# Audio tower: the values of two attention heads mixed together, in two column groups

**Profiler page.** One profiled execution on the slowest core, in us unless ns is written; L12 is line 12 of the kernel. 1 busy time (PEld: TensorE's weight loads), 2 busy tenths in 40 slices (PEclk: granted clock), 3 DMA queues, 4 the chain that ended last, 5 costly groups with the idle time before them and its releaser, 6 DMA issues.

```text
span 2780.6 us, 42285 instructions
## 1 busy us (share of the span) xinstructions
PE 2440.7 (88%) x14639; PEld 1758.8 (63%) x14639; DVE 1262.2 (45%) x3754; ACT 1185.7 (43%) x3056; POOL 770.7 (28%) x936
## 2 busy tenths in 40 slices
PE   3798999999899998999985999968999999998682
PEld 3456565565655556555563888846888888887572
DVE  2445555555455555455543111113545444554554
ACT  0163544546355463554622333314554454554341
POOL 0001020210302012020211111135555466454473
PEclk9898999999999899999986999977999999998897
DMA  6484000000000000000001455520000000000575
GB/s 193 148 332 151 1 9 1 8 1 1 7 1 7 1 2 5 1 5 1 5 1 42 148 160 160 163 88 8 9 14 10 10 16 16 9 9 9 157 218 154
DMA packets 110996, 158.43 MB, mean 57 GB/s; under 512 B 24583, under 2 KB 72764, under 8 KB 105366
## 3 DMA queue, kind: packets, MB, share of 16 engines
q1 hardware_dynamic: 94978, 131.89, 15.2%
q0 software_dynamic: 15808, 23.83, 2.8%
HBM read 90.03 MB, written 71.85 MB: 58 GB/s over the span
## 4 chain that ended last, share of the span: by engine, by line
PE 72%; DVE 7%; POOL 5%; SPq 5%; DMA 4%; issue 4%; ACT 2%; DVEq 0%; POOLq 0%
PE psO L1908 14%; PE psT L1895 11%; PE psS L1875 6%; PE psS L1878 5%; PE psO L1918 5%; PE psS L2100 4%; PE psT L2111 3%; DMA arena<-in_L_ffn_b 2%; POOL ln_r L755 1%; PE psT L1926 1%; PE psS L2145 1%; PE psS L2148 1%; PE psS L2035 1%; PE psG L1856 1%; PE psG L1979 1%
## 5 line engine op out<-in xcount | busy, mean ns | idle before, releaser
L1008 ACT ACTIVATE prob<-psS,nmax 126x252 f32<-126x252 f32 (+1 forms) x1280 | 508.3, 456 | 138.7 <-DVE nmax L1345 68.1
L1021 ACT COPY probT<-psT 126x252 f32<-126x252 f32 (+1 forms) x832 | 322.9, 422 | 437.5 <-PE psT L1895 435.3
L1895 PE MATMUL psT<-ident,prob 126*126 126x126 f32 x2304 | 387.5, 288 | 30.9 <-DVE o_all L1364 17.9
L1347 DVE TENSOR_REDUCE nmax<-psS 126x2 f32<-126x504 f32 x384 | 259.2, 680 | 295.5 <-PE psS L1878 292.5
L1895 PEld LDWEIGHTS psT<-ident,prob 126*126 126x126 f32 x2304 | 249.5, 145 | 113.3 <-issue 30.7
L1908 PE MATMUL psO<-probT,v 126*17 126x252 f32 x1024 | 260.1, 379 | 0.0
L1878 PEld LDWEIGHTS psS<-ks,qs 24*126 24x126 f32 (+1 forms) x768 | 110.6, 189 | 148.0 <-issue 136.7
L1918 PE MATMUL psO<-arena,probT 126*126 126x33 f32 x1536 | 195.7, 265 | 0.3
L1918 PEld LDWEIGHTS psO<-arena,probT 126*126 126x126 f32 x1536 | 193.6, 194 | 1.2 <-ACT probT L1021 1.1
L753 POOL TENSOR_TENSOR ln_e<-ln_mv,eps_t 126x4 f32<-126x4 f32 x48 | 9.7, 201 | 654.4 <-DVE ln_mv L1292 648.8
L1344 DVE TENSOR_REDUCE nmax<-psS 126x1 f32<-126x126 f32 x256 | 73.6, 287 | 254.1 <-PE psS L1881 252.1
(11 more groups left out here) (387 smaller groups left out, 4331.8 us busy)
## 6 DMA issues: line engine op xcount, KB each, us to landing
slot<-arena SPq DMA_DIRECT2D x34, 1023.8 KB
arena<-in_L_ffn_w SPq DMA_DIRECT2D x128, 256.0 KB
arena<-both_w SPq DMA_DIRECT2D x78, 256.0 KB
slot_x<-arena SPq DMA_DIRECT2D x8, 1008.0 KB
arena<-slot_x SPq DMA_DIRECT2D x64, 126.0 KB
slot_y<-arena POOLq DMA_DIRECT2D x64, 126.0 KB, 3.8
arena<-slot SPq DMA_DIRECT2D x78, 65.0 KB
both_w<-in_L_ffn_w SPq DMA_DIRECT2D x2, 2048.0 KB
```

The lines of the kernel that those rows point to most:

```text
L1008: last = a.activation(prob[m % 2][:, t, 0:keys], psS[m % S_RING][0:TOK, t * 256:t * 256 + keys], ACT.Exp, bias=nmax[:, m % 4, t:t + 1])
L1021: return nc.scalar.copy(dst, src) if eng is act else nc.vector.tensor_copy(dst, src)
L1347: v.tensor_reduce(nmax[:, m % 4, :], s[0:TOK, :].rearrange("p (t k) -> p t k", t=2)[:, :, 0:SEQ], AX.X, ALU.max, negate=True).then_inc(max ...
L1895: last = nc.tensor.transpose(psT[m % 2][0:TOK, c * SEQ + t * TOK:c * SEQ + (t + 1) * TOK], prob[m % 2][:, t, c * TOK:(c + 1) * TOK], ident ...
```

**Starting point.**

| what | value |
|---|---|
| median of 3 runs | 2796.99 us (2791.19 to 2798.6) |
| the profiled execution, its own time | 2782.38 us |
| its span | 2780.6 us |
| mean granted TensorE clock | 0.929 of full |
| TensorE matmul busy | 2440.7 us (88%) |
| VectorE busy | 1262.2 us (45%) |
| ScalarE busy | 1185.7 us (43%) |
| value matmuls of phase B on the chain that ended last (psO L1908) | 14% |

**Task.**

```python
# first attention (differential)
scores = jnp.einsum('bhnd,bhmd->bhnm', q, k)          # 2*8 heads of 8
attn = jax.nn.softmax(scores, axis=-1).reshape(B, HEADS, 2, N, N)
attn = attn[:, :, 0] - lam * attn[:, :, 1]
out = jnp.einsum('bhnm,bhmd->bhnd', attn, v)          # values of 16
# second attention
scores = jnp.einsum('bqhd,bkhd->bhqk', q, k) * dh ** (-0.5)   # 8 heads of 16
p = jax.nn.softmax(scores, axis=-1)
attn_out = jnp.einsum('bhqk,bkhd->bqhd', p, v).reshape(B, S, H) @ wo
```

**Patch.** In phase B the values of heads m and m + 1 (m even) are mixed in one call, in the step of head m + 2 and after its transposes. The matmuls go by halves of the keys: first half of head m, first half of head m + 1, second half of head m, second half of head m + 1. Heads m and m + 1 write to neighbouring groups of 32 partitions of `psO`, so successive matmuls alternate between two column groups. `sums_to_tokens` gets a wait of its own for the copy of head m - 1, as no `mix` stands before it any more. Phase D keeps `mix`.

```diff
             def mix(m):
                 b, n = m // H, m % H
                 out_, before_ = taken(phase, off, m)
                 hold(pe, out_, phase, i, before_ + 1)
-                if phase == "B":
-                    if m % 4 == 0 and m >= 4:
-                        hold(pe, sums_out, phase, i, (off + m) // 4)
-                    j = 32 * (n % 4)
-                    for c in range(2):
-                        last = mmul(psO[j:j + vd + 1, 0:SEQ], v_of(2 * b + c, n // heads_a_value), probT[m % 2][:, c * SEQ:(c + 1) * SEQ],
-                                    start=c == 0, stop=c == 1)
-                    last.then_inc(mixed.sem, 1)
-                    return
...
+            def mix_two(m):
+
+                for k in (m, m + 1):
+                    out_, before_ = taken(phase, off, k)
+                    hold(pe, out_, phase, i, before_ + 1)
+                if m % 4 == 0 and m >= 4:
+                    hold(pe, sums_out, phase, i, (off + m) // 4)
+                for c in range(2):
+                    for k in (m, m + 1):
+                        b, n = k // H, k % H
+                        j = 32 * (n % 4)
+                        last = mmul(psO[j:j + vd + 1, 0:SEQ], v_of(2 * b + c, n // heads_a_value), probT[k % 2][:, c * SEQ:(c + 1) * SEQ],
+                                    start=c == 0, stop=c == 1)
+                        if c == 1:
+                            last.then_inc(mixed.sem, 1)
...
                 turn(m)
-                if m:
+                if phase == "B":
+                    if m >= 2 and m % 2 == 0:
+                        mix_two(m - 2)
+                elif m:
                     mix(m - 1)
                 if phase == "B" and m >= 5 and m % 4 == 1:
+                    out_, before_ = taken(phase, off, m - 1)
+                    hold(pe, out_, phase, i, before_ + 1)
                     sums_to_tokens((m - 5) // 4)
                 if beside is not None:
                     beside(m)
-            mix(steps - 1)
             if phase == "B":
+                mix_two(steps - 2)
                 sums_to_tokens(steps // 4 - 1)
+            else:
+                mix(steps - 1)
```

**Predicted.** The prediction took TensorE to bound the kernel where the change acts; 124 us saved by overlap less 45 us given back made 79 us gained, 2718 us, between 2675 and 2805 us, with 0.70 for faster.

**After the run.** Faster: a run takes 6.2% less time than it did.

The changed kernel takes 2617.86 us, the median of 4 runs (2611.74 to 2621.95), against 2794.09 us for the kernel before (median of 4, 2777.05 to 2798.6). The ratio is 0.9378 with a 95% interval of 0.9334 to 0.9422: 176 us are gone. The profiled execution took 2621.95 us, with a span of 2620.2 us and a mean granted TensorE clock of 0.925 (before: 2782.38, 2780.6 and 0.929), so 160 us of it can be followed in the two traces.

What follows compares the result with a forecast made beforehand.

Steps and rivals of the forecast that it cites:

- TensorE bounds this stretch: Phase B, 149 to 1486 us of the kernel before: TensorE was said to set the pace, busy 1247.47 of 1337 us.
- the likelier case: Value matmuls of paired heads: neighbours in different column groups run side by side; otherwise nothing saved, 2816 us (0.17 for slower).
- no row shows two column groups at once: Profile rows of the kernel before: said to hold no example of the overlap, which rested on the skill's independent tiles.
- the two records of one matmul still queue: Value matmuls in phase B: the two records of each matmul were said to start one after the other, 0.215 us apart.
- eight slots become five: Mixing of a pair of heads: three slots of 0.215 us saved, 0.645 us per pair, 124 us over 192 pairs.
- 45 us: Loss from later copies of even heads and of the sums of four heads: about 0.47 us for each of 96 groups.
- 79 us forecast: Net gain for the whole kernel: 124 us from overlap less 45 us given back, ending at 2718 us.
- a step fall to 1.63 us: One head's step in the first attention: from 1.95 to about 1.63 us, still above ScalarE's 1.42 us of work.

**Why the prediction missed.**

The main cause of the outcome: matmuls that write to two different column groups ran completely side by side, so that mixing two heads took 0.96 us of TensorE's time and not 1.90 us. That is 0.94 us for each of 192 pairs, 181 us. The mixing of two heads is eight records in the trace, four for each head. With both heads sent to one column group, and order and waits kept, the eight records took 1.88 us and not 1.03 us, and the kernel 2733 us and not 2618 us.

**What bounds.** The prediction said that TensorE bounds this stretch and that what is taken from its value matmuls is taken from the time. That held: TensorE lost 184 us of busy time there and the stretch 159 us.

**Whether groups overlap.** The prediction took it as the likelier case and said that no row shows two column groups at once. The case was right, the reading was not: at the end of each attention of the kernel before, the mixings of the last two heads, in neighbouring column groups, already stood together, 16 times in all:

```profile
712.73 1.76 PE L1908 MATMUL psO<-probT,v 126*17 126x252 f32 x8
...
713.47 0.54 PEld L1908 LDWEIGHTS psO<-probT,v 126*17 126x17 f32 x4 [0.20 <-ACT probT L1021]
```

The last head had to wait for its copy and began 0.74 us after the first record, where the fifth record of one column group would begin after 4 x 0.215 = 0.86 us; the eight records lasted 1.76 us and not 1.88 us. So the overlap could be read before the change, though not how far it goes when both heads are ready.

**How far they overlap: the step that failed.** The records of one column group start 0.215 us apart; call that a slot. The prediction said that "the two records of one matmul still queue" and that "eight slots become five", 0.645 us a pair and 124 us in all. The trace shows four slots, the eight records in 1.03 us. The count to five assumed that records start in the order of the program, so that the second record of a head holds up the other head. They do not: with both matmuls of one head placed in front of both of the other, where starts in the order of the program would make seven slots and 1.67 us, the records still took 1.04 us and the kernel 2625 us. One slot more is 0.215 us, 41 us over 192 pairs. The remaining 16 of the missing 57 us (181 - 124) are what a mixing takes beyond its four slots, 0.95 - 4 x 0.215 = 0.09 us: a pair pays it once and not twice, which had not been counted.

**What comes back.** The prediction gave back 45 us: the copy of an even head starts later, and the sums of four heads are turned back to tokens without a mixing in front of them, in which ScalarE could copy them. TensorE's idle time grew by 25 us, so the term was 20 us too large, and it sits elsewhere. The wait for the copy of the sums, for which the 45 us were reckoned, grew from 6.9 to 7.6 us only. 12.2 us are waits for the copy of the second head, all of them at the end of an attention, and 7.6 us more are waits for VectorE's division behind the sums.

**The sum.** 79 us forecast, 57 us more overlap and 20 us less given back are 156 us; the stretch shows 159 us and the spans 160 us. The medians differ by 176 us. The remaining 16 us are not in the traces: the profiled execution of before, 2782.38 us, lies 12 us below its median, and that of after, 2621.95 us, 4 us above its own.

**ScalarE.** The prediction let a step fall to 1.63 us and kept it above ScalarE's 1.42 us of work. In a pair of the trace after, a step lasts 1.53 us (3.06 us for two heads), and ScalarE idles 0.45 us in front of the copy that follows the second pair. In that pair it did not become the bound, and 0.45 us for two heads is the room left.

**The clock.** It did not make the gain: by the granted clock of the stretch (0.96 before, 0.95 after, in 160 slices) it took an estimated 56.0 us before and 56.3 us after.

**What to carry to other kernels.**

Matmuls with few output rows (17 here) can share TensorE: where two independent ones wrote to different groups of 32 partitions and stood together in the program, the second head cost 0.01 us where they alternated and 0.02 us where one head followed the other. Before a forecast of such an overlap, look in the trace for places where two such matmuls already stand together. Collecting them has its own price, in buffers that must live for two heads and in waits for copies (25 us more idle time here against 181 us saved). When a control experiment misses its time, read the granted clock of the stretch before the mechanism is doubted: when both heads were sent to one column group, the kernel came out 47 us below the forecast, and an estimated 39 us of phase B were clock.

**What the runs showed of the hardware.**

A matmul in a second column group overtook one of the first group that was ahead of it in the program: eight records in 1.04 us, two of them within the first 0.12 us, with the order A A B B, where the records of one column group start 0.215 us apart. The trace does not name the head of a record; that it is the other head that runs beside the first follows from the run with both heads in one column group, where the eight took 1.88 us. The Trainium skill, "TensorE: Matmul & The Clock Gate", section The mechanism, says that matmuls start and end strictly in program order. This case's trace does not agree with it for the starts: in program order the second record would have started 0.215 us after the first.

Weight loads of two column groups overlap in the same way. The kernel after, weight loads alone:

```profile
641.26 0.54 PEld L1924 LDWEIGHTS psO<-probT,v 126*17 126x17 f32 x8 [0.16 <-issue]
```

Eight loads in two column groups lie within 0.54 us; eight in one group were spread over 1.39 us.

The granted clock of phase B did not follow TensorE's busy share: busy for 93% before (1247.47 of 1337) at a mean clock of 0.96, for 90% after at 0.95, and for 92% at 0.99 with both heads in one column group. These are means of stretches at 2.4 GHz and shorter ones at 1.2 GHz. What sets it stays open.
